# Output projection of a cross-attention kernel: eight products a batch instead of nine

### What does this kernel compute?

```python
q = heads(x @ to_q_w)
out = 0
for seg, wk, wv in segments:                 # 77, 4, 4 and 43 tokens
    k, v = heads(ctx[:, seg] @ wk), heads(ctx[:, seg] @ wv)
    out = out + merge(softmax(q @ k.T / 4) @ v)
return out @ to_out_w + to_out_b + x         # 320 x 320 weights, 320 biases
```

### What does the change do?

A batch's projection is made of eight products. The third block of `oT_raw` now holds its 64 channels twice, in rows 0 to 63 and again in rows 64 to 127; the second copy is made by ScalarE (`double`, one instruction for two batches). Its rounded part then meets, in one product, the rounded weights in rows 0 to 63 and the weights' remainder in rows 64 to 127. The remainder part of the third block is written in rows 0 to 63 alone, against rounded weights, and its rows 64 to 127 hold constants, with ones in two rows over the bias's rounded part and remainder. So `oT_low` is two instructions instead of one (blocks 0 and 1, then 64 rows of block 2), with a wait between them and one behind them. The weights are laid out once, at the start.

```diff
--- before.py
+++ after.py
@@ -40,7 +40,7 @@
 NSM = SE - SA
 N_SMALL = len(SMALL) * MKV
 N_CONSTS = 3
-N_PADS = 3
+N_PADS = 4
 
 
 FIRST = [("q", 0), ("q", 1), ("q", 2), ("kv", 0), ("kv", 1), ("kv", 2)]
@@ -165,6 +165,7 @@
             .rearrange("p (g m b t) -> p g m b t", g=G, m=MKV, b=NB)
         wq_raw = pT[:, :, :].rearrange("p h s -> p (h s)")[:, G * MKV * NB * NSM:G * MKV * NB * NSM + 3 * C]\
             .rearrange("p (k c) -> p k c", k=3)
+        bo_raw = oT_raw[:, :, :, :].rearrange("p i k s -> p (i k s)")[:, 0:C]
         wo_raw = y_all[:, 0:3 * C].rearrange("p (k c) -> p k c", k=3)
         v_flat = v_pad[:, :, :, :].rearrange("p b h w -> p (b h w)")
         w0_raw = v_flat.rearrange("p (k c) -> p k c", k=CK)
@@ -222,10 +223,14 @@
         tr_copied = sem("tr_copied")
         pv_filled = sem("pv_filled")
         oT_copied = sem("oT_copied")
+        oT_doubled = sem("oT_doubled")
         oT_hi_made = sem("oT_hi_made")
+        oT_lo_begun = sem("oT_lo_begun")
         oT_lo_made = sem("oT_lo_made")
         wo_hi_made = sem("wo_hi_made")
         wo_lo_made = sem("wo_lo_made")
+        wo_rows_made = sem("wo_rows_made")
+        wo_made = sem("wo_made")
         y_filled = sem("y_filled")
         y_made = sem("y_made")
         y_stored = [sem(f"y_stored{i}") for i in range(2)]
@@ -339,9 +344,11 @@
                 load_w(w0_raw if s == 0 else w3, s, 1, w_kv_loaded[1])
             load_x(1)
             sp.dma_start(wo_raw[:, 0:2, :], wo[0:2 * P, :].rearrange("(k p) c -> p k c", p=P)).then_inc(w_o_loaded, 16)
-            sp.dma_start(wo_raw[0:CT, 2, :], wo[2 * P:C, :]).then_inc(w_o_loaded, 16)
+            for at in (0, P - CT):
+                sp.dma_start(wo_raw[at:at + CT, 2, :], wo[2 * P:C, :]).then_inc(w_o_loaded, 16)
             sp.wait_ge(pads_made, N_PADS)
-            sp.dma_start(wo_raw[CT:CT + 1, 2, :], bo.rearrange("(a c) -> a c", a=1)).then_inc(w_o_loaded, 16)
+            for at in (CT, CT + RG):
+                sp.dma_start(bo_raw[at:at + 1, :], bo.rearrange("(a c) -> a c", a=1)).then_inc(w_o_loaded, 16)
             sp.wait_ge(small_freed, len(SMALL) * MK)
             for half in range(2):
                 sp.dma_start(small_k2[half * CT:(half + 1) * CT, :, :], small_all[0:CT, 0, 2, 2 * half:2 * half + 2, :])\
@@ -437,8 +444,14 @@
 
                 b = g * NB + s
                 pool.wait_ge(oT_hi_made, b + 1)
-                pool.tensor_tensor(oT[1][:, s % 2, :, :], oT_raw[:, s % 2, :, :], oT[0][:, s % 2, :, :].bitcast(fp32),
+                pool.tensor_tensor(oT[1][:, s % 2, 0:2, :], oT_raw[:, s % 2, 0:2, :], oT[0][:, s % 2, 0:2, :].bitcast(fp32),
+                                   ALU.subtract).then_inc(oT_lo_begun, 1)
+
+                pool.wait_ge(oT_lo_begun, b + 1)
+                pool.tensor_tensor(oT[1][0:CT, s % 2, 2, :], oT_raw[0:CT, s % 2, 2, :], oT[0][0:CT, s % 2, 2, :].bitcast(fp32),
                                    ALU.subtract).then_inc(oT_lo_made, 1)
+
+                pool.wait_ge(oT_lo_made, b + 1)
 
             def few_source(g, m):
 
@@ -622,6 +635,8 @@
                 b = g * NB + s
                 ring = ring_ps[RING.index(("pv", n, s)) % 2]
                 act.wait_ge(pv_filled, b + 1)
+                if isinstance(g, int) and (g, s) == (0, 0):
+                    act.wait_ge(wo_made, 1)
 
                 after(act, oT_lo_made, b - s % 2)
                 raw = oT_raw[:, s % 2, 0:2, :]
@@ -633,10 +648,16 @@
                 else:
                     first.then_inc(oT_copied, 1)
 
+            def double(g, s):
+
+                act.wait_ge(oT_copied, g * NB + s + 1)
+                act.activation(oT_raw[CT:P, :, 2, :], oT_raw[0:CT, :, 2, :], ACT.Copy).then_inc(oT_doubled, 1)
+
             def oT_high(g, s):
 
                 b = g * NB + s
                 act.wait_ge(oT_copied, b + 1)
+                act.wait_ge(oT_doubled, g * (NB // 2) + s // 2 + 1)
 
                 after(act, y_filled, b - 1)
                 act.activation(oT[0][:, s % 2, :, :], oT_raw[:, s % 2, :, :], ACT.Copy).then_inc(oT_hi_made, 1)
@@ -664,8 +685,19 @@
             for a in range(2):
                 evacuate_third(0, a)
             evacuate_values(0)
-            act.wait_ge(w_o_loaded, 16 * 3)
+            act.wait_ge(w_o_loaded, 16 * 5)
             act.activation(w_o[0][:, :, :], wo_raw[:, :, :], ACT.Copy).then_inc(wo_hi_made, 1)
+            for i in range(2):
+                act.activation(oT[1][CT:P, i, 2, :], oT_raw[CT:P, 1, 2, :], ACT.Copy).then_inc(wo_rows_made, 1)
+
+            def lay_out_wo():
+
+                act.wait_ge(wo_lo_made, 1)
+                act.activation(w_o[0][CT:P, 2, :], w_o[1][CT:P, 2, :].bitcast(fp32), ACT.Copy).then_inc(wo_rows_made, 1)
+                act.activation(w_o[1][0:CT, 2, :], w_o[0][0:CT, 2, :].bitcast(fp32), ACT.Copy).then_inc(wo_rows_made, 1)
+
+                act.wait_ge(wo_rows_made, 3)
+                act.activation(w_o[1][CT:P, 2, :], bo_raw[CT:P, :], ACT.Copy).then_inc(wo_rows_made, 1)
 
             def slot(g, n):
 
@@ -674,6 +706,8 @@
                 nxt, u = unit_of(g, n + 1)
                 if live(nxt, G):
                     exponent(nxt, u)
+                if isinstance(g, int) and (g, n) == (0, 0):
+                    lay_out_wo()
                 if n == 0:
                     if live(g, G):
                         evacuate(g, ("kv", 3))
@@ -701,6 +735,7 @@
                     copy_pT(g, n, 3)
                 if n == 2:
                     if live(g - 1, G):
+                        double(g - 1, 2)
                         oT_high(g - 1, 2)
                     if live(g + 1, G):
                         evacuate(g + 1, ("q", 1))
@@ -733,6 +768,7 @@
                         x_high(g + 2, 1)
                     copy_pT(g, n, 0)
                     if live(g, G):
+                        double(g, 0)
                         oT_high(g, 0)
                         oT_high(g, 1)
                     if live(g + 1, G):
@@ -828,10 +864,11 @@
                 dve.tensor_tensor(y[:, s % 2, :], ps[:, 0:C], x_res[:, s % 2, :], ALU.add).then_inc(y_made, 1)
 
             dve.memset(w_q2[CT:P, 2, :], 0.0).then_inc(w_q2_padded, 1)
-            dve.memset(wo_raw[CT:P, 2, :], 0.0).then_inc(pads_made, 1)
-            dve.memset(oT_raw[CT:P, :, 2, :], 0.0).then_inc(pads_made, 1)
-            dve.wait_ge(pads_made, N_PADS - 1)
-            dve.memset(oT_raw[CT:CT + 1, :, 2, :], 1.0).then_inc(pads_made, 1)
+            dve.memset(bo_raw[CT:P, :], 0.0).then_inc(pads_made, 1)
+            dve.memset(oT_raw[CT:P, 1, 2, :], 0.0).then_inc(pads_made, 1)
+            dve.wait_ge(pads_made, 2)
+            for at in (CT, CT + RG):
+                dve.memset(oT_raw[at:at + 1, 1, 2, :], 1.0).then_inc(pads_made, 1)
 
             dve.wait_ge(ident_made, 1)
             heads = ident[:, :].rearrange("p (r a d) -> p a r d", a=2, d=D)
@@ -847,8 +884,16 @@
                     dve.tensor_copy(small_all[:, :, m, :, k:k + NB].rearrange("p g b t -> p t g b"),
                                     ring_ps[n % 2][:, :].rearrange("p (t g b) -> p t g b", t=NB, g=G)).then_inc(small_freed, 1)
 
+            def bias_low():
+
+                dve.wait_ge(wo_rows_made, 5)
+                rows = w_o[1][CT + RG:P, 2, :]
+                dve.tensor_tensor(rows, bo_raw[CT + RG:P, :], rows.bitcast(fp32), ALU.subtract).then_inc(wo_made, 1)
+
             def slot(g, n):
 
+                if isinstance(g, int) and (g, n) == (0, 2):
+                    bias_low()
                 nxt, u = unit_of(g, n + 1)
                 if live(nxt, G):
                     reduce_max(nxt, u)
@@ -1086,12 +1131,14 @@
                 wait_bank(g, ("y", s))
                 ps = job_ps[bank_of(g, ("y", s))]
                 if isinstance(g, int) and (g, s) == (1, 0):
-                    pe.wait_ge(wo_lo_made, 1)
+                    pe.wait_ge(wo_made, 1)
                 pe.wait_ge(oT_lo_made, (g - 1) * NB + s + 1)
-                for k in range(3):
+                for k in range(2):
                     for a, c in ((0, 0), (0, 1), (1, 0)):
-                        last = pe.matmul(ps[:, 0:C], oT[a][:, s % 2, k, :], w_o[c][:, k, :],
-                                         start=(k == 0 and (a, c) == (0, 0)), stop=(k == 2 and (a, c) == (1, 0)))
+                        pe.matmul(ps[:, 0:C], oT[a][:, s % 2, k, :], w_o[c][:, k, :], start=(k == 0 and (a, c) == (0, 0)),
+                                  stop=False)
+                for a in range(2):
+                    last = pe.matmul(ps[:, 0:C], oT[a][:, s % 2, 2, :], w_o[a][:, 2, :], start=False, stop=(a == 1))
                 last.then_inc(y_filled, 1)
 
             pe.wait_ge(w_q_loaded, 16 * N_W_Q)
```

### What does the profiler show before the change?

One profiled execution on the slowest core, in us unless ns is written; L12 is line 12 of the kernel. 1 busy time (PEld: TensorE's weight loads), 2 busy tenths in 40 slices (PEclk: granted clock), 3 DMA queues, 4 the chain that ended last, 5 costly groups with the idle time before them and its releaser, 6 DMA issues.

```text
span 1489.5 us, 45024 instructions
## 1 busy us (share of the span) xinstructions
PE 1457.3 (98%) x15928; PEld 1294.7 (87%) x15928; DVE 1277.6 (86%) x1747; ACT 1130.4 (76%) x1926; POOL 1033.3 (69%) x1065
## 2 busy tenths in 40 slices
PE   7989999999999999999999999999999999999996
PEld 3578999989999999989998899999999999888995
DVE  2498888889888889888888988888988888898894
ACT  2267887887787887788787778788778878777874
POOL 1367767677767767676767776776767676777664
PEclk9999999999999999999999999999999999999999
DMA  8155455455445455545445544545554544554542
GB/s 293 52 197 198 172 209 188 165 209 211 175 182 203 176 196 198 203 168 212 185 167 210 209 178 182 203 175 197 198 203 163 216 183 167 211 205 169 198 155 96
DMA packets 111136, 278.36 MB, mean 187 GB/s; under 512 B 16449, under 2 KB 61954, under 8 KB 111106
## 3 DMA queue, kind: packets, MB, share of 16 engines
q1 hardware_dynamic: 111106, 277.95, 50.9%
HBM read 88.71 MB, written 23.51 MB: 75 GB/s over the span
## 4 chain that ended last, share of the span: by engine, by line
POOL 51%; issue 33%; PE 10%; DMA 2%; POOLq 1%; ACT 1%; SPq 1%; DVE 0%; ACTq 0%
POOL probs L430 29%; POOL oT L440 6%; POOL c L411 5%; POOL x_lo L419 4%; POOL probs L433 4%; PE ring_ps L892 2%; POOL k_T L463 1%; PE job_ps L1093 1%; POOL vT L476 1%; PE job_ps L941 1%; PE ring_ps L1060 1%; PE s_ps L1018 1%; PE job_ps L952 1%; PE ring_ps L1078 1%; DMA probs_r<-probs 1%
## 5 line engine op out<-in xcount | busy, mean ns | idle before, releaser
L430 POOL TENSOR_TENSOR probs<-probs,rl 128x1232 f32<-128x1232 f32 (+1 forms) x318 | 574.9, 1830 | 109.7 <-DVE rl L802 109.7
L617 ACT ACTIVATE pT<-ring_ps 128x512 f32<-128x512 f32 x640 | 380.0, 600 | 162.4 <-PE ring_ps L1060 153.3
L759 DVE TENSOR_REDUCE m_seg<-s_ps 128x16 f32<-128x1232 f32 x320 | 355.8, 1154 | 143.0 <-PE s_ps L1018 141.6
L773 DVE TENSOR_TENSOR probs<-s_ps,m_seg 128x1232 f32<-128x1232 f32 x320 | 354.0, 1149 | 0.0
L791 DVE TENSOR_REDUCE l_seg<-probs 128x16 f32<-128x1232 f32 x320 | 352.5, 1144 | 0.0
L1060 PE MATMUL ring_ps<-ident_r,probs_r 128*128 128x128 f32 x2528 | 312.3, 249 | 12.2 <-DMA probs_r<-probs 7.8
L600 ACT ACTIVATE probs<-probs 128x2048 f32<-128x2048 f32 x160 | 306.3, 1915 | 1.1 <-DVE probs L777 1.0
L941 PE MATMUL job_ps<-c,w 128*128 128x312 f32 x1860 | 303.9, 312 | 0.3 <-issue 0.3
L1060 PEld LDWEIGHTS ring_ps<-ident_r,probs_r 128*128 128x128 f32 x2528 | 279.1, 141 | 24.3 <-issue 7.5
L941 PEld LDWEIGHTS job_ps<-c,w 128*128 128x128 f32 x1860 | 268.2, 188 | 12.3 <-issue 12.3
L419 POOL TENSOR_TENSOR x_lo<-x_raw,x_hi 128x512 fp32r<-128x512 f32 x93 | 118.2, 1283 | 159.0 <-ACT x_hi L594 159.0
(11 more groups left out here) (73 smaller groups left out, 1500.4 us busy)
## 6 DMA issues: line engine op xcount, KB each, us to landing
probs_r<-probs SPq DMA_DIRECT2D x316, 512.0 KB, 2.9
c_in<-in_cT SPq DMA_DIRECT2D x32, 960.0 KB
x_raw<-in_xT SPq DMA_DIRECT2D x32, 768.0 KB, 4.4
x_res<-in_x SPq DMA_DIRECT2D x128, 160.0 KB, 3.1
out<-y_all SPq DMA_DIRECT2D x128, 160.0 KB, 2.9
small<-small_scratch SPq DMA_DIRECT2D x31, 80.0 KB, 4.4
small_scratch<-pT SPq DMA_DIRECT2D x1, 2400.0 KB, 10.2
small_k<-small_scratch SPq DMA_DIRECT2D x62, 4.0 KB, 3.6
```

Source lines behind the costliest of these rows:

```text
L430: pool.tensor_tensor(pr[:, :, a:e], pr[:, :, a:e], r[:, :, s:s + 1].broadcast_to((P, UH, e - a)), ALU.mult)
L617: act.activation(pT[:, h:h + QH, :], ring[:, :].rearrange("p (h s) -> p h s", h=QH), ACT.Copy)\
L759: dve.tensor_reduce(m_seg[:, :, k:k + 1], s_heads[:, :, a:e], axis=AX.X, op=ALU.max).then_inc(max_reduced, 1)
L773: dve.tensor_tensor(pr[:, :, a:e], s_heads[:, :, a:e], m_seg[:, :, k:k + 1].broadcast_to((P, UH, e - a)), ALU.subtract)
```

### How long did it take before?

| | us |
|---|---|
| time, median of 3 runs (lowest to highest) | 1491.36 (1490.66 to 1491.53) |
| time of the profiled execution | 1491.34 |
| its span | 1489.5 |
| PE busy | 1457.3 (98%) |
| VectorE busy | 1277.6 (86%) |
| ScalarE busy | 1130.4 (76%) |
| GpSimd busy | 1033.3 (69%) |
| mean granted TensorE clock | 0.996 of full speed |

### What did the forecast say?

PE bounds the kernel before; after the change PE waits for a move each group: 1.1 - 0.3 - 0.47, about +0.3 us, +9 us over 31 groups less what the ends give back. Predicted 1498 us, 80% between 1473 and 1507.

### Faster or slower?

Change in run time: +1.5%.

The kernel after takes 1513.89 us (1511.06 to 1515.09, four runs), beside 1491.09 us for the kernel before in the same session (1490.66 to 1491.53): 22.8 us more, a ratio of 1.0148 (95% interval 1.0136 to 1.016). The forecast was 1498 us and at most 1507, with a chance of 0.53 for a slower kernel. The direction and the wait for the move were foretold; the size was not, and nor was a second wait of PE.

What follows compares the result with a forecast made beforehand.

Steps and rivals of the forecast that it cites:

- the wait for the move: PE in slot 1 was to stand still for a move in every group, making the group about 0.3 us longer.
- A product is worth 0.155 us, 0.62 us a group: PE's projections: nine products, 0.155 us apiece; one less a batch saves 0.62 us a group, 19.8 us in all.
- A chain through ScalarE, GpSimd and the move is nearly as tight as PE: From slot 4's first transpose through the other engines back to PE in slot 1, with about 0.3 us to spare.
- Only three of four shortened projections count, 0.47 us: The part of PE's cycle outside the chain holds three of the four shortened projections, 0.47 us less a group.
- The chain grows by 1.1 us: Between slot 4's first transpose and slot 1: ScalarE's doubling 0.3 us and its wait 0.1, GpSimd's split 0.7 more.
- PE waits only for the move: The only new wait of PE the prediction named was for a move, in every group; it gave no other.
- The sum: Per group 1.1 - 0.3 - 0.47, about +0.3 us; +9 us over 31 groups, less what first and last give back.
- The one-time layout costs nothing: The one-time work on the weights falls at the start, where ScalarE is idle for 13 us, and costs nothing.

### Why the direction was right and the size wrong

The main cause: the doubling on ScalarE and the split remainder on GpSimd lengthened the chain that ends in the move of a unit, so that the move was issued 1.58 us late and PE began 1.16 us late behind it in every group. The group of four batches grew from 44.04 to 44.76 us although its projections shrank. With the doubling and the split remainder both taken out the kernel took 1474.4 us, against 1513.89 with them and 1491 before. Taking out one was not enough: without the doubling it took 1491.56 us, with the remainder in one instruction 1497.29. The forecast gave a slower kernel 0.53, so the direction was little more than an even chance; the mechanism behind it, PE waiting for the move in every group, was the one that the runs showed.

- **A product is worth 0.155 us, 0.62 us a group.** Nearly right: eight take 1.25 us against 1.39 for nine, and with no added work a group is 43.46 us, 0.58 less; the whole kernel gained 17.0 us where 19.8 were reckoned.
- **A chain through ScalarE, GpSimd and the move is nearly as tight as PE.** Right. PE waits for the move 31 times in the kernel after, once a group. The spare time was put at 0.3 us; it was 0.42 (the move is issued 1.58 us later, PE begins 1.16 later).
- **Only three of four shortened projections count, 0.47 us.** Right: with the ninth product put back and the added work kept the kernel took 1527.45 us, 13.6 more, near 31 x 0.47 = 14.6, where all four would make 19.8.
- **The chain grows by 1.1 us.** This is the step that failed, a mis-sized term: it grew by 1.58. ScalarE's part was put at 0.4 us, 0.3 for the doubling and 0.1 for the wait behind it, and measured 0.68: 0.41 for the doubling, 0.11 for the wait, 0.13 lost ahead of it, which had no term, and 0.03 elsewhere. GpSimd's was put at 0.7 us and measured 0.92. Its instructions at 0.73 and 0.46 us were right (0.74 and 0.45), and 0.45 us of the 0.92 are theirs; four waits on its own result took the other 0.47 us, near 0.1 us for each as reckoned. Part of this miss is addition: twice 0.2 us and four times 0.1 make 0.8, not 0.7. The Trainium skill says in GPSIMD Engine Reference, section 2.1 (Instruction dispatch), that an instruction with a write completes when its data has landed in memory, and that this holds back what waits on its semaphore and not the next instruction. The trace agrees: without the waits GpSimd begins the second remainder 0.97 us after the first although one lasts 1.01, and with them it stands still for 0.07 to 0.16 us after each end.
- **PE waits only for the move.** Wrong, and not seen at all: the doubling also delays the third block of keys, whose scores began 0.23 us after them already before, which is the bare hand-over (0.22 us where PE stood waiting for them). With GpSimd's remainder put back into one instruction this wait alone stayed at 13.1 us in 31 pieces and kept the group at 44.13 us. In the full change the wait for the move lies behind it on the same stretch, so it adds nothing to the group; by itself it uses up the gain.
- **The sum.** Put in as measured, 1.58 - 0.42 - 0.47 = 0.69 us a group, near the 0.72 us that the traces show. Over 26 steady groups that is 18.8 us; 1.7 us at the start and 2.0 us in the last groups and the tail make 22.5 us, the difference of the two spans. The forecast of 0.3 us a group was the small difference of three numbers, and an error of 0.48 us in one of them, with 0.12 back from another, more than doubled it. The upper bound of 1507 us left room for 0.5 us a group, too little for that. The forecast also took some 2 us off for the first and last groups; 31 groups at 0.72 us alone make 22.4 us, so nothing came back there. Whether the start's 1.7 us belongs to the change stays open: PE's scores of an early slot 0 begin at 112.33 us before and at 114.03 after, but with the ninth product put back and all added work kept they begin at 112.31.
- **The one-time layout costs nothing.** Not told apart from that spread of the start: the run that reached the early slot 0 at 112.31 us had the layout too.

What made the loss was where the work stood. With the doubling moved ahead by one instruction, into 0.53 us in which ScalarE waited for PE anyway, the full work took 1494.04 us, 19.9 less. That it did not get below the kernel before is GpSimd's part: without the doubling, and with the split kept, the kernel took 1491.56 us.

The Trainium skill, Perfetto Trace Analysis, section Identifying the Most-Contended Engine, advises to optimise the engine of highest occupancy first, and to judge TensorE by the rate of its arithmetic and the busy share of its weight loads rather than by the busy share of its products. By either busy share PE was the first here (products 98%, weight loads 87% of the span, VectorE 86%), and taking work from it did help by 17.0 us when nothing was put elsewhere. But ScalarE at 76% and GpSimd at 69% had none or 0.42 us to give on these paths, and busy shares over the span do not show that.

### What carries over to other kernels?

When a change moves work off the engine that bounds the time, write the cycle out: from which instruction of that engine a chain leaves, when it comes back, and how much time is spare at every place where it comes back, the earliest included. Busy shares of 69% and 76% said nothing of it here. A late return costs its delay less that spare time, once a round, and less what the bounding engine saves in the round. Before giving up such a change, look for the engine's own gap ahead of the chain and put the work there. And price a split instruction with its waits on itself, from starts and not from durations.

### What did the hardware show?

- GpSimd needs 0.74 us for 128x256 and 0.45 us for 64x128 elements of a two-input subtraction, 1.01 us for 128x384; half the rows gave nothing that shows beside the number of columns (0.27 to 0.29 us for each further 128 columns; the scaling of 128x128 elements took 0.44 us). Split in two with a wait behind each, one such remainder took 1.43 us from start to the next start in place of 0.97.
- ScalarE needed 0.41 us to copy 64x256 elements from rows 0 to 63 to rows 64 to 127, and began it 0.13 us later behind the copy ahead than the rounding had begun there before. It began 0.02 us after the end of the copy ahead, where the rounding had begun 0.11 us before that end; in the other slot in which it stands (717.14 us, behind an exponent that ended at 717.12) and where it was moved ahead (728.20, behind 728.17) there was no overlap either. Why is not settled; no run isolates it.
